# VectorE's comparison numbers and the split's high parts held in PSUM in a two-layer graph network

**Profiler page.** How to read it: one execution, slowest core, us unless ns; L and a number is a source line. 1 busy time by engine, 2 the same in 40 slices (tenths; PEclk the granted TensorE clock), 3 DMA queues, 4 the chain that set the end, 5 groups by cost and what they waited for, 6 DMA issues and landing times.

```text
span 1254.4 us, 27355 instructions
## 1 busy us (share of the span) xinstructions
PE 1122.6 (89%) x8382; PEld 1011.9 (81%) x8383; DVE 524.6 (42%) x1467; ACT 337.7 (27%) x415; POOL 942.1 (75%) x937
## 2 busy tenths in 40 slices
PE   3678999998989999998985899988997999999998
PEld 3357888888879999987873799988896999998787
DVE  7955555444433333334326323323233333334332
ACT  4311111111354544322214400000004444432323
POOL 7887777777777777777737777777777777777775
PEclk9989999999979999998987899999997999999798
DMA  4354444454434444444325555545433444444344
GB/s 120 92 185 133 133 133 140 141 149 133 137 106 122 125 120 126 118 120 116 113 63 161 171 168 168 154 150 168 145 105 107 126 121 121 124 117 124 114 116 130
DMA packets 78275, 163.56 MB, mean 130 GB/s; under 512 B 16359, under 2 KB 48709, under 8 KB 78204
## 3 DMA queue, kind: packets, MB, share of 16 engines
q0 software_dynamic: 43680, 119.33, 32.9%
q1 hardware_dynamic: 34524, 43.27, 10.8%
HBM read 147.59 MB, written 14.95 MB: 130 GB/s over the span
## 4 chain that ended last, share of the span: by engine, by line
PE 61%; POOL 12%; issue 7%; DMA 6%; DVE 1%; DVEq 1%; ACT 0%; POOLq 0%; ACTq 0%
PE bank L595 21%; PE bank L611 15%; POOL rows L461 12%; PE bank L657 9%; PE bank L624 8%; DMA rows<-hidden,src_now 4%; PE bank L570 3%; DMA rows<-in_x_dram,src_now 2%; PE bank L636 2%; PE bank L576 1%; PE bank L727 1%; PE bank L564 1%; DVEq L1096 0%; DVE sums L1114 0%; DVE sums L1051 0%
## 5 line engine op out<-in xcount | busy, mean ns | idle before, releaser
L461 POOL DMA_INDIRECT rows<-in_x_dram,src_now x465 | 485.9, 1045 | 144.4 <-issue 103.0
L461 POOL DMA_INDIRECT rows<-hidden,src_now x445 | 438.5, 985 | 138.3 <-issue 98.4
L1051 DVE TENSOR_TENSOR sums<-sums,bank 128x192 f32 x678 | 239.2, 353 | 540.6 <-PE bank L611 225.7
L624 PE MATMUL bank<-onehot,rows 128*128 128x96 f32 x1880 | 263.7, 287 | 50.9 <-DMA rows<-hidden,src_now 25.8
L595 PE MATMUL bank<-weights,packed 128*125 128x256 f32 x1216 | 303.8, 388 | 0.0
L624 PEld LDWEIGHTS bank<-onehot,rows 128*128 128x128 f32 x1880 | 243.3, 202 | 62.2 <-issue 59.0
L657 PE MATMUL bank<-sums 128*128 128x192 f16 x2760 | 272.2, 249 | 6.8 <-DVE sums L1114 6.8
L611 PEld LDWEIGHTS bank<-onehot,rows 128*128 128x128 f32 x1760 | 242.3, 200 | 42.4 <-issue 21.7
L657 PEld LDWEIGHTS bank<-sums 128*128 128x128 bf16 x2760 | 240.3, 100 | 33.1 <-issue 9.8
L611 PE MATMUL bank<-onehot,rows 128*128 128x96 f32 x1760 | 245.9, 283 | 23.2 <-DVE onehot L1044 7.1
L595 PEld LDWEIGHTS bank<-weights,packed 128*125 128x125 f32 x1216 | 217.8, 192 | 25.1 <-issue 0.5
(11 more groups left out here) (98 smaller groups left out, 344.3 us busy)
## 6 DMA issues: line engine op xcount, KB each, us to landing
quad_dram<-sums SPq DMA_DIRECT2D x40, 240.0 KB, 2.2
sums<-quad_dram SPq DMA_DIRECT2D x10, 960.0 KB, 5.4
rows<-in_x_dram,src_now POOLq DMA_INDIRECT x465, 2.8
rows<-hidden,src_now POOLq DMA_INDIRECT x445, 2.8
weights<-in_L_gnn_W_dram SPq DMA_DIRECT2D x16, 256.0 KB
own<-in_x_dram SPq DMA_DIRECT2D x20, 125.0 KB
hidden<-result SPq DMA_DIRECT2D x20, 125.0 KB
own<-hidden SPq DMA_DIRECT2D x20, 125.0 KB
```

Of the source, the lines that this page charges most:

```text
L461: return pool.indirect_dma_start(out=rows[:, buf, :], out_offset=None, in_=table, in_offset=bass.IndirectOffsetOnAxis(ap=index, axis=0))
L624: mm = pe.matmul(to[:, h, :], rows[:, i % RING, h * P:(h + 1) * P], onehot[:, i % RING, :], start=i == first, stop=i == stop - 1)
L1051: return dve.tensor_tensor(part, part, to, ALU.add)
```

**Old kernel.**

- Time, median of 3: 1252.67 us (1252.56 to 1259.01)
- Profiled execution's own time: 1256.34 us
- Its span: 1254.4 us
- Busy: TensorE matmul, weight load: 1122.6 us (89%), 1011.9 us (81%)
- Busy: VectorE, ScalarE, GpSimd: 524.6 (42%), 337.7 (27%), 942.1 us (75%)
- Chain that ended last: TensorE 61%, GpSimd 12%, issue 7%, DMA 6%, VectorE 1%

**Reference program.**

```python
def _rgcn_layer(x, W, self_w, b, src, dst, edge_type, num_nodes):
    xW = jnp.einsum('ni,rio->rno', x, W)
    msg = xW[edge_type, src]
    agg = jax.ops.segment_sum(msg, dst, num_segments=num_nodes)
    return agg + x @ self_w + b
h = jax.nn.relu(_rgcn_layer(x, W1, self_w1, b1, ...))
out = _layernorm(x + _rgcn_layer(h, W2, self_w2, b2, ...), axis=-1)
```

**Change tried.**

- The row of column numbers 0 to 959 (f16) is made once by GpSimd in SBUF and copied by VectorE into PSUM bank 2; the one-hots, the spot compares (128 columns) and the hot compares (960 columns) read it there. The two SBUF rows `iota_row` and `count_to` go.
- Bank 2 was a product bank of the mixed stretches of both layers; two are left there.
- The split of source rows runs in 11 pieces of up to 2 row tiles (6 of up to 4 before), with four landing buffers. The bf16 part is now multiplied by a bf16 identity on TensorE into bank 3, and VectorE subtracts that from the f32 rest; before, it subtracted the bf16 part in SBUF.
- The slots of builds and `dense` are moved by a few, and two small transposes go to bank 7 and earlier slots.

```diff
-    LENGTHS = [28, 28, 24, 22, 21, 21, 19, 18, 19, 18, 14]
+    LENGTHS = [32, 27, 24, 22, 21, 20, 18, 18, 18, 18, 14]
     FIRST = 4
...
     build_slot += [2 + b for b in range(MOST - HOT[0])]
-    unit_slot[1] = [24 + p * 59 // 4 + u * 13 // UNITS for p in range(QUADS[1]) for u in range(UNITS)]
+    unit_slot[1] = [28 + p * 58 // 4 + u * 13 // UNITS for p in range(QUADS[1]) for u in range(UNITS)]
     late = [b >= HOT[0] for b in range(MOST)]
...
-    SPLIT = [(P, 0, 4), (P, 4, 8), (P, 8, 12), (P, 12, 16), (P, 16, KT - 1), (KREST, KT - 1, KT)]
-    PACE, SPLIT_FROM = 4, [3, 0]
-    split_at = [[[(c, j) for c in range(len(SPLIT)) for j in range(4) if SPLIT_FROM[layer] + PACE * c + j == slot]
+    LAND = 2
+    SPLIT = [(P, k, min(k + LAND, KT - 1)) for k in range(0, KT - 1, LAND)] + [(KREST, KT - 1, KT)]
+    SPLIT_FROM = [6, 0]
+
+    split_at = [[[(c, j) for c in range(len(SPLIT)) for j in range(2) if SPLIT_FROM[layer] + 2 * c + 1 + j == slot]
                  for slot in range(MIXED[layer])] for layer in range(2)]
...
         key_now = sb("key_now", [P, 2, RING], F32)
-        iota_row = sb("iota_row", [P, P], F16)
+        ident16 = sb("ident16", [P, P], BF16)
         src_gen = sb("src_gen", [P, 1], U32)
...
         AT_LANDING = OVL + PARTS * XS
-        LANDED = 4 * D
+        LANDED, LANDINGS = LAND * D, 4
         landing = [sums[:, 0, AT_LANDING + i * LANDED:AT_LANDING + (i + 1) * LANDED].rearrange("p (k d) -> p k d", d=D)
-                   for i in range(2)]
+                   for i in range(LANDINGS)]
         quads = [sums[:, 1, OVL + i * QS // 2:OVL + (i + 1) * QS // 2].bitcast(F16).rearrange(
...
         step = [sums[:, 1, AT_STEP + i * SW:AT_STEP + (i + 1) * SW].bitcast(BF16) for i in range(TR)]
-        AT_COUNT = AT_STEP + TR * SW
-        count_to = sums[:, 1, AT_COUNT:AT_COUNT + SW].bitcast(F16)
-        AT_SPOT = AT_COUNT + SW
+        count_first = sums[:, 1, AT_STEP:AT_STEP + SW].bitcast(F16)
+        AT_SPOT = AT_STEP + TR * SW
         spot = sums[:, 1, AT_SPOT:AT_SPOT + SPOTS * P].bitcast(BF16).rearrange("p (a b) -> p a b", b=P)
...
         hot_step = sums[:, 1, AT_TABLE + MOST:AT_TABLE + 2 * MOST]
-        assert AT_TABLE + 2 * MOST <= ACC and AT_LANDING + 2 * LANDED <= ACC and SPLIT[-1][2] == KT
+        assert AT_TABLE + 2 * MOST <= ACC and AT_LANDING + LANDINGS * LANDED <= ACC and SPLIT[-1][2] == KT
...
         banks = [ps(f"bank{i}", [P, 512]) for i in range(8)]
-        PRODUCTS = [[0, 1, 2], [0, 1, 3, 6]]
+        PRODUCTS = [[0, 1], [0, 1, 3, 6]]
...
+        ps_count = banks[2].bitcast(F16)[:, 0:STEPS]
+        ps_part = banks[3][:, 0:LAND * D].rearrange("p (k d) -> p k d", d=D)
         ps_dense = banks[3][:, 0:HALVES * QUAD * CW].rearrange("p (h g c) -> p h g c", h=HALVES, g=QUAD)
...
         turned = [banks[i] for i in (4, 5, 6, 7, 0, 1, 3)]
-        ps_widest = banks[3][0:1, 0:P]
-        ps_last = banks[3][0:1, 0:NT]
+        ps_widest = banks[7][0:1, 0:P]
+        ps_last = banks[7][0:1, 0:NT]
...
                 for c, (many, a, z) in enumerate(SPLIT):
-                    if c >= 2:
-                        sp.wait_ge(parted, PIECES_X * layer + c - 1)
-                    sp.dma_start(landing[c % 2][0:many, 0:z - a, :],
-                                 table[a * P:a * P + (z - a) * many, :].rearrange("(k p) d -> p k d", p=many)).then_inc(dense_in[c % 2], 16)
+                    if c >= LANDINGS:
+                        sp.wait_ge(parted, PIECES_X * layer + c - LANDINGS + 1)
+                    sp.dma_start(landing[c % LANDINGS][0:many, 0:z - a, :],
+                                 table[a * P:a * P + (z - a) * many, :].rearrange("(k p) d -> p k d", p=many)).then_inc(dense_in[c % LANDINGS], 16)
...
                                base=0, pattern=[[-1, P]], channel_multiplier=1).then_inc(s_const, 1)
-            pool.iota(iota_row[:, :], [[1, P]], base=0, channel_multiplier=0,
+            pool.iota(count_first, [[1, STEPS]], base=0, channel_multiplier=0,
                       allow_small_or_imprecise_dtypes=True).then_inc(s_iota, 1)
...
-            def count():
-                pool.iota(count_to, [[1, STEPS]], base=0, channel_multiplier=0,
-                          allow_small_or_imprecise_dtypes=True).then_inc(s_count_to, 1)
-
-            count()
             pool.memset(sums[:, 0, CLEAR_POOL[0]:CLEAR_DVE[0]], 0.0).then_inc(cleared_pool, 1)
...
                     pool.wait_ge(transformed, F0 + NT)
-                    count()
                     pool.wait_ge(hidden_out, 16 * (F0 + NT))
...
                 pe.wait_ge(stepped, b + 1)
+                if opens and n == 1:
+                    pe.wait_ge(s_width, 1)
                 for i in range(CHUNKS):
...
                 mm.then_inc(built, 1)
+
+            def spread_part(layer, c, j):
+                many, a, z = SPLIT[c]
+                pe.wait_ge([part_high, part_middle][j], PIECES_X * layer + c + 1)
+                if j:
+                    pe.wait_ge(rest_left, PIECES_X * layer + c + 1)
+                elif c:
+                    pe.wait_ge(parted, PIECES_X * layer + c)
+                else:
+                    pe.wait_ge(s_ident16, 1)
+                pe.matmul(ps_part[0:many, 0:z - a, :], ident16[0:many, 0:many], parts_x[j][0:many, a:z, :],
+                          start=True, stop=True).then_inc(spread_out, 1)
...
                         pe.wait_ge(s_width, 1)
-                if p == 0:
-                    pe.wait_ge(parted, PIECES_X * layer + [c for c, (_, a, z) in enumerate(SPLIT) if a <= k < z][0] + 1)
+                if layer == p == u == 0 or layer and u == 0:
+                    pe.wait_ge(parted, PIECES_X * (layer + 1))
                 K = P if k < KT - 1 else KREST
...
                         multiply_group(layer, closes[layer][i])
+                    if layer == 0 and i == 6:
+                        turn_last()
                     if layer == 0 and i == 8:
-                        turn_last()
-                    if layer == 0 and i == 12:
                         turn_widest()
...
                         dense(layer, u)
+                    for c, j in split_at[layer][i]:
+                        spread_part(layer, c, j)
                 pe.wait_ge(hot_added, QUAD * (layer * QUADS[0] + QUADS[layer]))
...
             clear_first(0, CLEAR_ACT[0], CLEAR_POOL[0])
+            act.wait_ge(s_const, 2)
+            act.activation(ident16[:, :], ident[:, :], ACT.Copy).then_inc(s_ident16, 1)
             act.wait_ge(s_src, 16)
...
                 many, a, z = SPLIT[c]
-                part = [part_high, None, part_middle, None][j]
                 if j == 0:
-                    act.wait_ge(dense_in[c % 2], 16 * (PIECES_X // 2 * layer + c // 2 + 1))
+                    loads = layer * len(range(c % LANDINGS, PIECES_X, LANDINGS)) + c // LANDINGS + 1
+                    act.wait_ge(dense_in[c % LANDINGS], 16 * loads)
                 else:
                     act.wait_ge(rest_left, PIECES_X * layer + c + 1)
-                act.activation(parts_x[j // 2][0:many, a:z, :], landing[c % 2][0:many, 0:z - a, :], ACT.Copy).then_inc(part, 1)
+                act.activation(parts_x[j][0:many, a:z, :], landing[c % LANDINGS][0:many, 0:z - a, :],
+                               ACT.Copy).then_inc([part_high, part_middle][j], 1)
...
                     for c, j in split_at[layer][slot]:
-                        if j % 2 == 0:
-                            split(layer, c, j)
+                        if j == 0:
+                            split(layer, c, 0)
+                            split(layer, c, 1)
...
             dve.tensor_scalar(offset_f, least, float(R), ceiling, ALU.mult, ALU.min).then_inc(s_offset, 1)
+            dve.wait_ge(s_iota, 1)
+            dve.tensor_copy(ps_count.bitcast(F32), count_first.bitcast(F32)).then_inc(s_iota_ps, 1)
             dve.wait_ge(s_typ, 16)
...
             stage(key_col, key_now, 0, 1, 1).then_inc(keyed, 1)
-            dve.wait_ge(s_iota, 1)
+            dve.wait_ge(s_iota_ps, 1)
             dve.wait_ge(s_row, 2)
...
                 return dve.tensor_tensor(onehot[:, o:o + BATCH, :],
-                                         iota_row[:, None, 0:COLS].broadcast_to((P, BATCH, COLS)),
+                                         ps_count[:, None, 0:COLS].broadcast_to((P, BATCH, COLS)),
                                          key_now[:, buf, o:o + BATCH][:, :, None].broadcast_to((P, BATCH, COLS)),
...
                 dve.tensor_tensor(spot[:, k % 2 * SPOTS:k % 2 * SPOTS + many, :],
-                                  iota_row[:, None, :].broadcast_to((P, many, P)),
+                                  ps_count[:, None, 0:P].broadcast_to((P, many, P)),
                                   marks[:, :, None].broadcast_to((P, many, P)),
...
                     dve.wait_ge(built, b - TR + 1)
-                if b == 0:
-                    dve.wait_ge(s_count_to, 1)
-                if b == HOT[0]:
-                    dve.wait_ge(s_count_to, 2)
```

(25 more changed lines are left out.)

**Forecast.** It took GpSimd's gathers to set the pace beside hot-tile builds and splits, with VectorE setting the first block; 31 us felt of 36 removed, less 17 added, gives 14 us: 1238 us, 8 times in 10 between 1218 and 1260.

**Outcome.** Change in run time: +2.0%.

The changed kernel takes 1281.08 us (median of 4, 1278.37 to 1286.36), the kernel before 1255.4 us beside it: the ratio is 1.0199, 95% interval 1.0173 to 1.0226. It is about 25 us slower; 1238 was forecast, with 1260 as the upper end. The profiled execution of after took 1279.95 us, with a span of 1277.6 us.

What follows compares the result with a forecast made beforehand.

Steps and rivals of the forecast that it cites:

- what delayed the gathers: Hot-tile builds and row splits: VectorE's compares and subtractions on SBUF hold up GpSimd's gathers, 0.95 us undisturbed, up to 4.85.
- 36 us of delay: Gathers beside hot-tile builds and row splits, both layers: 36 us of delay removed, 31 counted as felt.
- 20 of the 36: First stretch, 42 to 100 us: 31 gathers brought from a mean of 1.58 to 0.95 us, removing 20 us.
- the compare: Hot-tile builds: the 960-column compare, 473 ns now, assumed 0.7 us from PSUM, with 1.14 us as bound.
- the 11 us put down for the first block: First block, set by VectorE: 48 compares at an assumed 0.7 us lengthen it by 11 us.
- The forecast's strongest case for the other side: First block: compare at 1.14 us adds 32 us, handshakes and banks 6, against 27 felt; about 1264 us; slower 0.16.
- the split's passage through TensorE: Row splits: half-size subtractions through TensorE add fixed costs and handshakes, 4 us.
- the banks: Mixed stretches: having two product banks adds perhaps 2 us.

**Why the prediction was wrong.**

**The main cause.** The change is slower by 25 us because two of its parts cost VectorE and TensorE more time and waits, in stretches where these set the pace, than the freed gathers are worth. The 960-column compare from PSUM takes 709 ns where it took 473 from SBUF; with this compare alone put back the kernel goes from 1281.1 to 1254.2 us. The split now brings each bf16 part into PSUM by a matmul with an identity matrix, at which TensorE, which keeps its program order, waits for other engines; with the split put back alone, as it was before, 1281.1 becomes 1256.9 us. With both put back the kernel takes 1236.6 us, 20 us less than before the change: that is what the other part, one-hots and 128-column compares read from PSUM, is worth. The steps add up from the kernel with only the product banks and slot tables changed: 1258.4 us, then 1236.6 with one-hots and 128-column compares in PSUM, 1256.9 with the 960-column compare there too, and 1281.1 with the split through TensorE too.

**Right: what delayed the gathers.** The prediction said that VectorE's operations on SBUF held up GpSimd. The mean gather fell from 1045 and 985 ns in the two layers to 954 and 953. The Trainium skill (SBUF — State Buffer, "Who interferes with whom") says that an instruction of VectorE with at most one input in SBUF and outside the two-port modes leaves GpSimd alone; the trace agrees, with 0.95 or 0.96 us for every gather in the first block from 24 us on.

**Wrong: that nearly all of the delay would be felt as gain.** The prediction took 36 us of delay off the gathers and counted 31 as gain, without a reason for that share. 20 of the 36 lay in the first block, of which it said itself that VectorE, full until 71.6 us, sets it. With the compare and the split in SBUF VectorE reached tile 30, by which it has made the 48 compares of the first block, 7.1 us earlier than before the change, and tile 60 10.6 us earlier. With the split in smaller pieces, still subtracted in SBUF, the mean gather at 24 to 100 us fell further, from 1.36 to 1.10 us (1.66 before the change), and VectorE reached these tiles 6.4 and 10.4 us earlier, which is no more. So 7 to 10 of the 20 us were felt: at 42 to 72 us VectorE was busy for 29.6 of 30 us before the change and for 29.5 in that kernel. The loops of cold tiles, for which the prediction had no term, gave some 5 us in layer 0.

Over the whole kernel, moving the one-hots and the 128-column compares gained some 22 us, from 1258.4 us with only the banks and tables changed to 1236.6. Moving the compare and the split as well took another 48 ns from the mean gather in layer 0 and 15 ns in layer 1 (1002 to 954, 968 to 953), 22 and 7 us in all, while the kernel became 44 us slower: by then VectorE and TensorE were late, not GpSimd. The trace of after shows it: a gather of 0.95 us with 7.30 us of idle time ahead of it, ended by TensorE's multiplication, which frees a slot of the ring of gathered rows.

**Right and wrong: the compare.** 0.7 us was assumed for one 960-column compare from PSUM, 0.709 was measured, and the 11 us put down for the first block were right: with the split put back, VectorE reached the end of tile 30 in layer 0 10.5 us later with the compare in PSUM than with it in SBUF. The step that failed is that the sum ended there. At tile 240 the difference was 18.4 us, and over the whole kernel 20 (1236.6 to 1256.9 us). The later builds of hot tiles are paced by it too: VectorE can make the compares of a slot only after the add of an earlier one, the add needs TensorE's product, and TensorE's build needs the compares. In the timeline of after one such wait reads

```profile
134.74 1.96 DVE L1098 TENSOR_SCALAR sums<-bank,sums 128x960 bf16<-128x960 f16 x3
135.55 0.96 PE L637 MATMUL bank<-sums 128*128 128x480 bf16 x2 [2.55 <-DVE sums L1088]
...
140.17 0.35 DVE L1072 TENSOR_TENSOR sums<-sums,bank 128x192 f32 x1 [3.47 <-PE bank L623]
```

TensorE waits 2.55 us for VectorE, then VectorE 3.47 us for TensorE. VectorE's busy share of 62% at 100 to 200 us hides that its work lies between two waits of the other engine. An idle operation of 0.26 us put before each compare in SBUF, with the split in SBUF too, raised 1236.6 to 1256.0 us, as much as reading PSUM did (1256.9), so VectorE's time accounts for it. The forecast's strongest case for the other side needed a compare of 1.14 us; with the split's passage beside it 0.71 us was enough.

The Trainium skill (VectorE: DVE Perf Modes, "Why PSUM operands drop a tier") says that an operand in PSUM takes away the mode that uses both read ports, and with it half of the rate of a 16-bit compare like this one. The trace agrees in direction: back to back 0.63 us for 960 columns against 0.38 from SBUF, which is 1.7 times and not twice the time of a compare.

**Wrong: the size of the split's passage through TensorE.** 4 us were put down for its fixed costs and handshakes. With the compare in SBUF the passage costs 19 us: 1254.2 us with it, 1235.0 us with the same pieces, buffers and slots subtracted in SBUF. By the times at which VectorE reaches the same tiles, 15 us of it lie in layer 1's mixed stretch, for whose split the prediction had no term of its own. There, at 670 to 730 us of after, TensorE waited 9.8 us for ScalarE's parts at ten identity matmuls, not counting 6.6 us at the layer's begin in which it had no gathered rows to multiply either, and the products of gathered rows stood behind them: with the passage GpSimd waited 21.8 us for these products in the first 103 us of the layer, without it 5.1. What the sum left out is this wait in program order: ScalarE rounds, TensorE copies, VectorE subtracts, and this twice for each of 11 pieces in two slots each, so that TensorE stands at each trip until another engine is done.

**Right: the banks.** Taking one of three product banks away was put at 2 us; with the new slot tables it makes no difference that can be measured (ratio to before 1.0003, 0.9984 to 1.0023).

What stays open: how much of the 11 us that after loses between tiles 60 and 160 of layer 0 is wait and how much TensorE's lower clock there (0.89 at 133 to 179 us, 1.00 before the change) was not separated. Nor was the passage's 15 us in layer 1. In the layer's first 43 us and the 47 after them, the granted clock was 0.80 and 0.78 with the passage, and 0.84 and 0.89 without it (the compare in SBUF in both), so a part may be the clock. Another part is the work of the 22 matmuls: an estimate from the timeline is 5 us at 0.21 to 0.23 us from the start of one to the next start, and 9 us where the clock is at half and this takes 0.42 us.

**What to carry to other kernels.**

Before an operand is moved to free one engine's path, price what the move does to the engine that runs the operation, and find which engine will be late next: the freed engine then only waits for it. Here the same move gained 20 us for operations that lose nothing by it (the 480-column one-hot took 657 ns from SBUF and 653 from PSUM) and lost as much for the one that does (709 ns instead of 473). A matmul put into a chain between two other engines can cost more than its own time, by the waits in TensorE's program order: here 19 us for 44 matmuls, each of which lets the next one start after some 0.2 us at the full clock. If the chain is short of slack, keep it off TensorE. And a delay of an engine is worth its length only where that engine is the one others wait for: price it against the engine that is full in that stretch.

**What was not expected of the hardware.**

The delays of the gathers don't add up. With the one-hots in PSUM, the mean gather of layer 0 was 954 ns with compare and split in PSUM, 957 with the subtractions alone in SBUF, 970 with the compares alone, and 1002 with both. The subtraction in 1024-column pieces and the compares together delay a gather far more than either does; with pieces of half the size it was 977, and with 1024-column pieces and an idle operation that reads PSUM ahead of each compare 973. That several operations in a row keep GpSimd out where one alone lets it in between would fit this, but it isn't shown: the kernels with a shorter mean are for the most part slower ones, in which GpSimd waits for TensorE's products and so issues its gathers at other moments.
